# The feed-forward weights' copy within DRAM, in three parts behind groups of moves

## The chip, the cores and the metric

The kernel runs on one core of a Trainium2 chip. The metric is the device time of one execution in microseconds (us). The core has a matrix engine (TensorE, PE), a vector engine (VectorE, DVE), a scalar engine (ScalarE, ACT), GpSimd (POOL) and SyncE (SP), which here only issues DMAs. The engines run their own instruction streams in order and meet by semaphores. All DMAs of this kernel are issued by SyncE and go to one queue on 16 DMA engines.

## What is computed

A transformer block over 8 sequences of 512 rows of width 256, in f32. Cut to what matters:

```
h = layernorm(x) * ln_scale + ln_bias
c_q, c_kv = h @ w_down_q.T, h @ w_down_kv.T              # width 128 each
q, k, v = c_q @ w_up_q.T, c_kv @ w_up_k.T, c_kv @ w_up_v.T   # 16 heads of 64
q, k = rope(q), rope(k)
a = softmax(q k^T / 8) v
x1 = layernorm(x + a @ w_out.T + x)
g = silu(x1 @ w1.T * s1) * (x1 @ w2.T * s2)              # 1024 wide
g = gelu(g @ h1.T * sh1); g = gelu(g @ h2.T * sh2)
out = layernorm(x1 + g @ w3.T * s3)
```

The reference also takes a top-k of the scores, which its result drops.

## The kernel before

There are two stages. The attention of all 8 sequences comes first; its results go to DRAM (`x1_dram`). Then the feed-forward network runs over the 8 sequences, with its weights (22528 columns of 128 rows, f32) resident in SBUF. Matrix products keep f32 precision by splitting an operand in a high and a low part.

Each engine's program is written as a `prologue`, a `body(0)`, a loop over `body(b)` for b = 1 to 6 and a `body(7)`. The text calls them sequences 0 to 7. The order of work in a body is written out by hand: tables say at which place between the heads' steps an engine does its share of the other work (the layer norm `ln`, the products `hT`, `c`, `qk`, `v`, the output product). Within body b the work of the next sequence is prepared: xn, its layer norm `ln1` on VectorE, and first groups of q and k.

The path of q and k: TensorE makes them for a group g of four heads; ScalarE copies them to `rq`; GpSimd multiplies with cos and sin (lines 385, 386) and combines the products into `rm` (391, 392); ScalarE writes the high part of `hl` (line 764) and GpSimd the low part (402); SyncE then moves each head's rows from `hl` to `q_st` (line 413) or `k_st` (line 416), in groups of 16 DMAs, `moves(b, w, g)`, w = 0 for q and 1 for k. Before ScalarE writes `hl` again it waits for the landing of the group that was moved out of it (`placed`). TensorE's scores read `q_st` and `k_st`.

SyncE's other DMAs in a body are: the load of x for the next sequence's layer norm into `xn` (line 431), loads of the weights in three pieces into the same `xn` (line 481), by which VectorE looks whether the weights have low bits, the store of x1 and the load of `xr`. Besides, a copy of the weights within DRAM, `wf` to `w_dram`, is made, one eighth (128 x 2816, 1408 KB) in each body (line 496). The feed-forward stage reads its weights from `w_dram`, behind a wait on `w_copied` in `load_weights`, when the last scores have been made. SyncE's stream is in order: what stands behind a wait for GpSimd's rotated heads waits too.

Of the kernel before, what the change touches and what calls it, by code (L numbers as in the profile page):

```python
# [36 lines left out]
NB, S, D = 8, 512, 256  # L37
# [105 lines left out]
WF_AT, WF_COLS = [], 0  # L143
# [64 lines left out]
def build(nc, x, w_dn, w_upq, w_upk, w_upv, w_o, ln_sb, rope, wf, s1, s2, sh1, sh2, s3, out):  # L208
    x1_dram = nc.dram_tensor("x1_dram", (NB, P, TT * D), F32, kind="Internal").ap()
    w_dram = nc.dram_tensor("w_dram", (P, WF_COLS), F32, kind="Internal").ap()  # L210
    with ExitStack() as keep:
        def sem(name):
            return keep.enter_context(nc.semaphore(name))
# [101 lines left out]
        w_copied = sem("w_copied")  # L315
# [29 lines left out]
        wf_v = wf.rearrange("p (b n) -> b p n", b=NB)  # L345
        w_copy_v = w_dram.rearrange("p (b n) -> b p n", b=NB)
# [58 lines left out]
        def attention_sync(sp):  # L405
            def move_head(w, slot, parts, j, signal):

                for e in range(2):
                    for half in range(2):
                        r0 = 64 * half + 32 * e  # L410
                        rows = parts[32 * j:32 * j + 32, e].rearrange("r a s -> r (a s)").bitcast(F32)
                        if w == 0:
                            sp.dma_start(q_st[r0:r0 + 32, slot, :].bitcast(F32),  # L413
                                         rows[:, half * S:(half + 1) * S]).then_inc(signal, 16)
                        else:
                            sp.dma_start(k_st[r0:r0 + 32, slot].rearrange("r a s -> r (a s)").bitcast(F32),  # L416
                                         rows).then_inc(signal, 16)

            def moves(b, w, g):

                sp.wait_ge(rope_lo, 2 * NG * b + (2 * g + w + 1))
                if not isinstance(b, int) or NG * b + g > 1:
                    sp.wait_ge(s_ready, 2 * GH * (NG * b + g + 1) - 4 * GH)
                for j in range(GH):
                    move_head(w, GH * (g % 2) + j, hl, j, placed[w][g % 2])

            def load_xn(b):  # L430
                sp.dma_start(xn[:], x_v[b]).then_inc(xn_loaded, 16)

            def load_xr(b):
                sp.dma_start(xr[:], x_v[b]).then_inc(xr_loaded, 16)

            def prologue():
# [23 lines left out]
                for j in range(GH):  # L460
                    move_head(0, GH + j, hl_1, j, placed[0][1])

            def load_w(parts):
                for i in parts:
                    at, cols = WF_AT[i]
                    sp.dma_start(w_r[:, at:at + cols].bitcast(F32), w_dram[:, at:at + cols]).then_inc(wf_loaded[i], 16)

            def store_x1(b):

                sp.wait_ge(ln2_chain, LN_STEPS * (b + 1))  # L470
                sp.dma_start(x1_v[b], xr[:]).then_inc(x1_stored, 16)

            def load_look(b, i, last):
                if i == 0 and not last:

                    sp.wait_ge(done["hT"], DT * b + 2 * DT)
                else:

                    sp.wait_ge(chunk_seen, LOOKS * b + (2 * i + 1))
                width = CHECKS[i]  # L480
                sp.dma_start(xn[:].rearrange("p t d -> p (t d)")[:, 0:width],
                             wf_v[b][:, 1024 * i:1024 * i + width]).then_inc(chunk_loaded, 16)

            def load_network():

                sp.wait_ge(rope_mul, 4 * NG * NB)
                sp.dma_start(xf[0][:], x1_v[0]).then_inc(xf_loaded[0], 16)

                sp.wait_ge(done["c"], 2 * NB)
                sp.dma_start(xf[1][:], x1_v[1]).then_inc(xf_loaded[1], 16)  # L490
                for i, s in enumerate((s1, s2, sh1, sh2)):
                    sp.dma_start(sc[:, i, :], s).then_inc(sc_loaded, 16)
                sp.dma_start(s3_sb[:], s3).then_inc(sc_loaded, 16)

            def body(b, first=False, last=False):
                sp.dma_start(w_copy_v[b], wf_v[b]).then_inc(w_copied, 16)
                if not first and not last:

                    sp.wait_ge(chunk_seen, LOOKS * b + 1)
                    load_xn(b + 1)  # L500
                moves(b, 1, 1)
                moves(b, 0, 2)
                moves(b, 1, 2)
                moves(b, 0, 3)
                load_look(b, 0, last)
                moves(b, 1, 3)
                if last:
                    load_network()
                if not first:
                    store_x1(b - 1)  # L510
                load_look(b, 1, last)
                if not last:
                    moves(b + 1, 0, 0)
                load_look(b, 2, last)
                if not first:

                    sp.wait_ge(x1_stored, 16 * b)
                    load_xr(b)
                if not last:
                    moves(b + 1, 1, 0)  # L520
                if not last:
                    moves(b + 1, 0, 1)

            def load_weights():

                sp.wait_ge(w_copied, 16 * NB)

                sp.wait_ge(s_ready, 2 * H * NB)
                load_w((0, 1, 2))

                sp.wait_ge(pv_done, TT * H * NB)
                load_w((3, 4))

            seqs(sp, body, prologue)
            load_weights()


# [843 lines left out]
        @block.sync  # L1381
        def _(sp):
            attention_sync(sp)
            network_sync(sp)
# [61 lines left out]
```

## Time and profile before

| | us |
|---|---|
| runs | 1842.66, 1845.84, 3458.32; median 1845.84 |
| the profiled execution | 1840.43 |
| its span | 1838.2 |
| TensorE busy | 1721.1 (94%) |
| VectorE busy | 1204.0 (65%) |
| ScalarE busy | 1231.2 (67%) |
| GpSimd busy | 704.7 (38%) |

The page of the profile lists the busy time of each engine, the chain of work that ended last, groups of instructions and DMA issues with the median time from issue to landing. The attention takes about the first 1200 us of the span, the network the rest. The copy (8 issues, 1408 KB each) lies in the attention alone. Besides the page the trace can be asked for an engine's timeline, for the chain in a window, for sums over stretches and for the DMAs issued in a window.

### The profile page before, as it was taken

How to read it: one execution, taken by the hardware profiler on the slowest of the kernel's cores; microseconds unless marked ns; L12 is line 12 of the kernel's file. 1: busy time of each engine (PE TensorE's matmuls, PEld its weight loads, DVE VectorE, ACT ScalarE, POOL GpSimd, SP SyncE). 2: the span in 40 equal slices, each digit the busy share in tenths (PEclk: the TensorE clock that was granted, in tenths of full speed). 3: DMA queues.
4: the chain of work that ended last, by engine and by line, in shares of the span. 5: the costliest groups of instructions: out<-in, count | busy, mean ns of one | idle time of the engine just before them, and what ended most of it. 6: DMA issues, size and time to landing. Idle time of an engine off the chain costs nothing.

```text
span 1838.2 us, 28820 instructions
## 1 busy us (share of the span) xinstructions
PE 1721.1 (94%) x8513; PEld 1381.7 (75%) x8513; DVE 1204.0 (65%) x2082; ACT 1231.2 (67%) x2494; POOL 704.7 (38%) x500
## 2 busy tenths in 40 slices
PE   5699999999999999989989988999999999999997
PEld 3477767767767767767767866888888888888886
DVE  6578789799799789799799778524242433334142
ACT  3588789788888889889879887534344443534342
POOL 2566666667666667657666661000000000000000
PEclk9899999999999999999999999999999999999999
DMA  5544546536436435545545544600000000000000
GB/s 164 136 111 105 134 94 147 130 89 154 127 89 152 129 92 139 135 99 134 137 101 127 132 104 113 252 12 1 24 24 1 23 0 23 0 23 11 12 12 12
DMA packets 72321, 160.92 MB, mean 88 GB/s; under 512 B 18576, under 2 KB 32144, under 8 KB 70544
## 3 DMA queue, kind: packets, MB, share of 16 engines
q1 hardware_dynamic: 72208, 159.74, 33.6%
q14 instruction: 82, 0.67, 0.1%
q8 instruction: 31, 0.51, 0.1%
HBM read 50.61 MB, written 19.92 MB: 38 GB/s over the span
## 4 chain that ended last, share of the span: by engine, by line
PE 54%; POOL 12%; issue 12%; DVE 10%; SPq 5%; ACT 3%; DMA 2%; DVEq 0%; POOLq 0%; ACTq 0%
PE bank L1207 32%; PE ps_s L619 4%; PE ps_t L632 4%; SPq L413 3%; PE bank_y L1207 3%; POOL hl L402 3%; POOL rm L386 3%; DVE pt_lo L869 3%; PE ps_v L645 3%; PE ps_v L646 2%; SPq L416 2%; PE ps_m L591 2%; DVE negmax L863 2%; POOL ua L1065 2%; POOL rm L385 2%
## 5 line engine op out<-in xcount | busy, mean ns | idle before, releaser
L869 DVE TENSOR_TENSOR pt_lo<-ps_t,pt_hi 128x512 fp32r<-128x512 f32 x512 | 336.8, 684 | 57.5 <-ACT pt_hi L741 55.7
L732 ACT ACTIVATE ex<-ps_s,negmax 128x512 f32<-128x512 f32 x512 | 348.4, 694 | 28.8 <-DVE negmax L863 28.2
L863 DVE TENSOR_REDUCE negmax<-ps_s 128x2 f32<-128x1024 f32 x256 | 311.2, 1216 | 72.9 <-PE ps_s L619 59.8
L741 ACT ACTIVATE pt_hi<-ps_t 128x512 fp32r<-128x512 f32 x512 | 293.1, 600 | 60.1 <-PE ps_t L632 46.5
L632 PE MATMUL ps_t<-ident,ex 128*128 128x128 f32 x2048 | 294.3, 274 | 18.7 <-DVE pt_lo L869 17.9
L632 PEld LDWEIGHTS ps_t<-ident,ex 128*128 128x128 f32 x2048 | 246.3, 141 | 78.2 <-DVE pt_lo L869 30.7
L619 PE MATMUL ps_s<-k_st,q_st 128*128 128x512 f32 x1024 | 294.3, 410 | 6.4 <-DMA k_st<-v_st 5.2
L645 PE MATMUL ps_v<-pt_hi,v_st 128*128 128x512 f32 x512 | 238.8, 466 | 42.2 <-DVE pt_lo L869 40.3
L1313 ACT ACTIVATE whole<-bank,sc 128x512 f32<-128x512 f32 x128 | 87.8, 686 | 249.9 <-PE bank L1207 249.8
L1207 PE MATMUL bank<-act_b,w_r 128*128 128x512 f32 x1024 | 233.4, 389 | 0.0
L1207 PE MATMUL bank<-act_a,w_r 128*128 128x512 f32 x1024 | 233.4, 389 | 0.0
L402 POOL TENSOR_TENSOR hl<-rm,hl 128x1024 fp32r<-128x1024 f32 x61 | 145.4, 2384 | 203.1 <-ACT hl L764 203.1
L1207 PEld LDWEIGHTS bank<-act_a,w_r 128*128 128x128 f32 x1024 | 192.2, 188 | 39.9
L1207 PEld LDWEIGHTS bank<-act_b,w_r 128*128 128x128 f32 x1024 | 192.2, 188 | 39.9
L619 PEld LDWEIGHTS ps_s<-k_st,q_st 128*128 128x128 f32 x1024 | 187.7, 192 | 42.9 <-issue 7.5
L1340 DVE TENSOR_TENSOR act_a<-whole,act_a 128x512 fp32r<-128x512 f32 x128 | 88.0, 687 | 188.6 <-ACT act_a L1292 187.8
L646 PE MATMUL ps_v<-pt_lo,v_st 128*128 128x512 f32 x512 | 204.2, 399 | 0.0
L385 POOL TENSOR_TENSOR rm<-rq,cs 128x512 f32<-128x512 f32 x122 | 161.3, 1322 | 102.9 <-ACT rq L786 70.9
L645 PEld LDWEIGHTS ps_v<-pt_hi,v_st 128*128 128x128 f32 x512 | 97.2, 190 | 95.7 <-DVE pt_lo L869 84.6
L386 POOL TENSOR_TENSOR rm<-rq,cs 128x512 f32<-128x512 f32 x122 | 162.3, 1330 | 0.0
L1065 POOL TENSOR_TENSOR ua<-ua,ub 128x512 f32<-128x512 f32 x64 | 82.2, 1285 | 143.7 <-ACT ub L749 143.7
L1340 DVE TENSOR_TENSOR act_b<-whole,act_b 128x512 fp32r<-128x512 f32 x64 | 43.5, 690 | 136.1 <-ACT act_b L1292 136.1
(151 smaller groups left out, 2466.5 us busy)
## 6 DMA issues: line engine op xcount, KB each, us to landing
k_st<-hl SPq DMA_DIRECT2D x496, 128.0 KB, 2.4
q_st<-hl SPq DMA_DIRECT2D x496, 64.0 KB, 2.0
w_dram<-wf SPq DMA_DIRECT2D x8, 1408.0 KB, 6.4
xn<-wf SPq DMA_DIRECT2D x16, 512.0 KB, 4.1
w_r<-w_dram SPq DMA_DIRECT2D x2, 4096.0 KB, 16.1
xn<-x SPq DMA_DIRECT2D x8, 512.0 KB, 6.8
xr<-x SPq DMA_DIRECT2D x8, 512.0 KB, 4.2
x_dram<-xr SPq DMA_DIRECT2D x8, 512.0 KB, 3.0
```

The lines of the kernel that those rows point to most:

```text
L385: ops.tensor_tensor(rm[:, 2 * e, :], rq[:, e, :], (cos, sin)[e], ALU.mult)
L386: ops.tensor_tensor(rm[:, 2 * e + 1, :], rq[:, e, :], (sin, cos)[e], ALU.mult).then_inc(rope_mul, 1)
L402: ops.tensor_tensor(hl[:, :, 1, :], rm[:, 0:2, :], hl[:, :, 0, :].bitcast(F32), ALU.subtract).then_inc(rope_lo, 1)
L619: ins = nc.tensor.matmul(ps_s[:, t, :], q_st[:, slot, t * P:(t + 1) * P], k_st[:, slot, part, :], start=part == 0, stop=part == 1)
L632: ins = nc.tensor.transpose(ps_t[:, kt % 2, t * P:(t + 1) * P], ex[:, h % 2, t, kt * P:(kt + 1) * P], ident[:])
L645: nc.tensor.matmul(ps_v[:], v_st[:, kt, h, :], pt_hi[:, kt % 2, :], start=kt == 0, stop=False)
L646: nc.tensor.matmul(ps_v[:], v_st[:, kt, h, :], pt_lo[:, kt % 2, :], start=False, stop=kt == TT - 1).then_inc(pv_done, 1)
L732: nc.scalar.activation(ex[:, h % 2, t, :], ps_s[:, t, :], ACT.Exp, bias=negmax[:, h % 2, t:t + 1], accum_out=rsum[:, h, t:t + 1]).then_inc ...
L741: nc.scalar.activation(pt_hi[:, kt % 2, :], ps_t[:, kt % 2, :], ACT.Copy).then_inc(pt_hi_done, 1)
L863: nc.vector.tensor_reduce(negmax[:, h % 2, 2 * pair:2 * pair + 2], ps_s[:, 2 * pair:2 * pair + 2, :], AX.X, ALU.max, negate=True).then_inc ...
L869: nc.vector.tensor_tensor(pt_lo[:, kt % 2, :], ps_t[:, kt % 2, :], pt_hi[:, kt % 2, :].bitcast(F32), ALU.subtract).then_inc(pt_lo_done, 1)
L1207: ins = nc.tensor.matmul(dst, w, xp, start=k + part == 0, stop=k + part == k_tiles)
```

## The change

The one copy at the head of each body goes. In its place three copies of 1024, 1024 and 768 columns are made, the first behind `moves(b, 1, 1)`, the second behind `moves(b, 0, 2)`, the third behind `moves(b, 1, 2)`. The semaphore count awaited before the weights are loaded is three times as large.

```diff
+            def copy_w(b, i):
+                first, past = 1024 * i, min(1024 * i + 1024, WF_COLS // NB)
+                sp.dma_start(w_copy_v[b][:, first:past], wf_v[b][:, first:past]).then_inc(w_copied, 16)
+
...
             def body(b, first=False, last=False):
-                sp.dma_start(w_copy_v[b], wf_v[b]).then_inc(w_copied, 16)
                 if not first and not last:
 
                     sp.wait_ge(chunk_seen, LOOKS * b + 1)
                     load_xn(b + 1)
                 moves(b, 1, 1)
+                copy_w(b, 0)
                 moves(b, 0, 2)
+                copy_w(b, 1)
                 moves(b, 1, 2)
+                copy_w(b, 2)
                 moves(b, 0, 3)
...
-                sp.wait_ge(w_copied, 16 * NB)
+                sp.wait_ge(w_copied, 3 * 16 * NB)
```

In SyncE's stream, the difference at the end of the prologue and in body 0 (`q_st<-at` is the prologue's last group of moves):

```order
 L413 DMA q_st<-at 32x512 x16
-L496 DMA w_dram<-wf 128x2816
 L416 DMA k_st<-hl 32x1024 x16
+L465 DMA w_dram<-wf 128x1024
 L413 DMA q_st<-hl 32x512 x16
+L465 DMA w_dram<-wf 128x1024
 L416 DMA k_st<-hl 32x1024 x16
+L465 DMA w_dram<-wf 128x768
 L413 DMA q_st<-hl 32x512 x16
```

The k moves now follow the q moves directly, and the parts of the copy stand one behind each of the next three groups.

At the head of the loop's body, where the load of xn stands (ISA rows are register work and waits):

```order
 L354 ISA
-L496 DMA w_dram<-wf 128x2816
-L499 ISA
 L431 ISA
 L431 DMA xn<-x 128x4x256
```

The load of xn is now the first DMA of the body. Further down in the same body:

```order
 L416 DMA k_st<-hl 32x1024 x16
+L465 ISA
+L465 DMA w_dram<-wf 128x1024
 L424 REGISTER_ALU
 L426 ISA
 L413 DMA q_st<-hl 32x512 x16
+L465 ISA
+L465 DMA w_dram<-wf 128x1024
 L424 REGISTER_ALU
 L416 DMA k_st<-hl 32x1024 x16
```

Each part stands between the last of 16 moves and the wait that opens the next group.

## Rows read from the trace of the kernel before

**Rows 1.** Page, part 1: busy us of each engine, share of span, instructions.

```profile
PE 1721.1 (94%) x8513; PEld 1381.7 (75%) x8513; DVE 1204.0 (65%) x2082; ACT 1231.2 (67%) x2494; POOL 704.7 (38%) x500
```

**Rows 2.** Busy time by stretch (length, engines with counts, clock, DMA, GB/s), sequences 1-4.

```profile
194.59:336.66 142.07, 132.66 (x698) 104.91 (x697) 118.82 (x196) 117.66 (x259) 90.86 (x65) 0.99 0.49 122
336.66:475.74 139.08, 130.74 (x695) 103.10 (x694) 120.01 (x196) 117.56 (x258) 90.58 (x64) 1.00 0.50 123
475.74:614.76 139.02, 131.28 (x697) 103.56 (x696) 120.04 (x196) 118.05 (x260) 91.02 (x64) 1.00 0.50 123
614.76:755.47 140.71, 133.00 (x698) 104.82 (x697) 120.32 (x196) 118.03 (x259) 91.12 (x64) 0.99 0.50 122
```

**Rows 3.** Chain of waits (start us, us, what), head of sequence 1.

```profile
194.59 0.62 SPq L496
195.53 7.87 DMA xn<-x
```

**Rows 4.** Timeline of VectorE (start, us, ..., idle before): first layer norm step, sequences 1, 2, 3, 6.

```profile
203.42 1.40 DVE L171 BATCH_NORM_STATS2 ln_st<-xn 128x6 f32<-128x256 f32 x4 [2.88 <-DMA xn<-x]
...
344.43 1.40 DVE L171 BATCH_NORM_STATS2 ln_st<-xn 128x6 f32<-128x256 f32 x4 [0.56 <-DMA xn<-x]
...
483.51 1.40 DVE L171 BATCH_NORM_STATS2 ln_st<-xn 128x6 f32<-128x256 f32 x4
...
902.95 1.41 DVE L171 BATCH_NORM_STATS2 ln_st<-xn 128x6 f32<-128x256 f32 x4 [0.28 <-DMA xn<-x]
```

**Rows 5.** Busy time by stretch, behind the wait in sequence 1.

```profile
208.00:212.00 4.00, 4.00 (x14) 2.86 (x13) 2.42 (x4) 2.01 (x5) 1.11 (x1) 0.57 0.69 151
```

**Rows 6.** Chain of waits, sequence 0: the copy's issue and the last k move.

```profile
58.86 0.60 SPq L496
...
70.04 3.95 DMA k_st<-hl
```

**Rows 7.** Timelines of ScalarE and of GpSimd, sequence 0.

```profile
74.07 1.06 ACT L764 ACTIVATE hl<-rm 128x1024 fp32r<-128x1024 f32 x1 [6.36 <-DMA k_st<-hl]
...
63.62 1.29 POOL L392 TENSOR_TENSOR rm<-rm 128x512 f32<-128x512 f32 x1
```

**Rows 8.** DMA issues (count, KB each, median us to landing); landing of line 431's loads.

```profile
w_dram<-wf SPq DMA_DIRECT2D x8, 1408.0 KB, 6.4
...
DMA to landing us min/median/max: 3.8/6.8/7.9
```

**Rows 9.** DMA issues of single k moves: issued 59.6, at 352.7, at 141.0.

```profile
k_st<-hl SPq DMA_DIRECT2D x1, 128.0 KB, 7.0
...
k_st<-hl SPq DMA_DIRECT2D x1, 128.0 KB, 2.4
...
k_st<-hl SPq DMA_DIRECT2D x1, 128.0 KB, 3.2
```

**Rows 10.** Timeline of SyncE (start, us, ..., count): groups of moves, sequences 0 and 2.

```profile
59.51 11.11 SPq L416 DMA_DIRECT2D k_st<-hl  x16
77.58 10.01 SPq L413 DMA_DIRECT2D q_st<-hl  x16
...
342.78 10.08 SPq L416 DMA_DIRECT2D k_st<-hl  x16
359.24 10.01 SPq L413 DMA_DIRECT2D q_st<-hl  x16
377.32 10.04 SPq L416 DMA_DIRECT2D k_st<-hl  x16
393.52 10.01 SPq L413 DMA_DIRECT2D q_st<-hl  x16
```

**Rows 11.** Timeline of ScalarE: writing hl in sequences 2 and 7.

```profile
355.58 1.06 ACT L764 ACTIVATE hl<-rm 128x1024 fp32r<-128x1024 f32 x1
...
389.76 1.08 ACT L764 ACTIVATE hl<-rm 128x1024 fp32r<-128x1024 f32 x1
...
1052.31 1.06 ACT L764 ACTIVATE hl<-rm 128x1024 fp32r<-128x1024 f32 x1 [0.57 <-DMA k_st<-hl]
```

## The prediction

> **What bounds the kernel now.** I read the page first: of 1838.2 us TensorE is busy 94%, VectorE 65%, ScalarE 67% [rows 1]. No queue is near its limit by those shares, so any gain from a transfer must come out of single waits. The table by stretches, cut at the issue of each sequence's copy, then gives the length of a sequence in the loop: 142.07, 139.08, 139.02 and 140.71 us for sequences 1 to 4, the first being sequence 0 [rows 2]. The undisturbed length is 139.0; sequence 1 loses 3.0 us and sequence 4 loses 1.7 us. The chain of waits says where sequence 1 loses it: it runs through SyncE's issue of the copy at 194.59, then through the load of xn, issued at 195.53, whose 7.87 us end in the first step of the layer norm [rows 3]. The timeline of VectorE shows the same wait as idle time before that step: 2.88 us in sequence 1, 0.56 in sequence 2, none in sequence 3, 0.28 in sequence 6 [rows 4]. Behind the first of them TensorE starves and its granted clock is 0.57 on average in 208 to 212 us, so part of those 4 us ran at the lower level (1.2 GHz of 2.4) [rows 5]. In the first sequence there is another wait. SyncE issues without a pause, the copy takes 0.60 us of it at 58.86 (the next move starts at 59.51), and the last of the k moves behind it takes 3.95 us to land [rows 6]. ScalarE, which may overwrite hl only then, stands for 6.36 us until 74.07, although GpSimd had its input ready at 64.9 (63.62 + 1.29) [rows 7].
>
> **The change, part by part.**
>
> *The copy taken off the head of a sequence.* In the loop the load of xn starts one copy issue sooner, 195.53 - 194.59 = 0.94 us [rows 3], and has no copy ahead of it on the same queue. Alone, this load lands in 3.8 us; the median with the copy ahead is 6.8, and the copy itself takes 6.4 [rows 8]. It should land 6.8 - 3.8 + 0.9 = 3.9 us sooner. The wait is worth less than that, as only what VectorE really stood idle comes back: 2.88 + 0.56 + 0.28 = 3.7 us over the loop [rows 4]; the largest of them, 2.88, is still under 3.9. Sequence 1 being 3.0 us longer than sequence 3 [rows 2] says that such idle time does reach the end, and nearly one for one. With the starvation gone, the low clock of [rows 5] should go too, but its price is inside those 3.0 us. So: -3.7 us, at least -1 (if another wait of the same engines absorbs it), at most -4.5.
>
> *The copy taken from between q's and k's moves in the first sequence.* There is no slack on SyncE there. The 16 k moves start 59.51 - 58.86 = 0.65 us sooner. The first of them, behind the copy, took 7.0 us to land, an ordinary last one 2.4 [rows 9], the last one of this group 3.95 [rows 6]; without a backlog of the copy it should be back at 2.4, another 1.55 us. ScalarE's stall of 6.36 us is long enough to give up all 2.2 and GpSimd's input is there, so all engines start 2.2 us sooner: -2.2 us. Bounds: -0.65 if the slow landing has another cause, -3.3 if the group's 11.1 us of issue also fall to the usual 10.0 [rows 6, 10].
>
> *The three parts, put behind moves.* 24 issues in place of 8, each some 0.6 us at the copy's rate [rows 6], so 16 more, 10 us on SyncE. What hides them: after each of the three groups SyncE waits for GpSimd's next rotated heads. In sequence 2 the groups end at 352.9, 369.3 and 387.4 and the next begin at 359.24, 377.32 and 393.52, gaps of 6.4, 8.1 and 6.2 us; the next issue never comes later, even with loop arithmetic of some 0.3 us. The first sequence has 7.0 us (70.6 to 77.58) [rows 10]. Were that cover gone, it would be up to 0.9 us for each of 24 places, 22 us. Nothing waits for the copy itself before the feed-forward weights are read, long after. Each part is 512 or 384 KB; a load of xn of 512 KB lands in 3.8 us [rows 8], so it is out of the engines before the next group. I cost the issues at 0.
>
> *What the parts may disturb.* The last move of the group in front is still in flight when the part is issued, 0.1 us behind it. ScalarE writes hl anew when that move has landed: in sequence 2 it does so at 355.58, the last issue having begun 0.6 before the group's end, at 352.3, and landed at 352.3 + 2.4 = 354.7; and at 389.76 against 386.8 + 2.4 = 389.2. So slack is 0.9 and 0.6 us, and in the last sequence it already waits 0.57 us [rows 9 to 11]. A queue works in order, and what comes behind a move in the trace mostly leaves it alone: bounds are 0, and 0.8 us a place, from the one last k move that a load of xn followed at once and that landed in 3.2 us instead of 2.4 [rows 9]. That would cost next to nothing where slack is 0.9, 0.2 us where it is 0.6, 0.8 twice in the last sequence: 0 to 3 us. I take 0, since that 3.2 belongs to a group that was slow to issue too.
>
> The Trainium skill (DMA: Bandwidth & Descriptors, Rules for kernel authors) speaks against the change: it advises to coalesce many small transfers into one large, and the same page puts a fixed cost of about 2 us on each DMA (Anatomy of one DMA). By it, as an estimate, 16 more transfers in series would add some 32 us; the trace shows no one waiting for any of these transfers, which is why the sum doesn't hold this term.
>
> *Sum.* -3.7 - 2.2 = -5.9 us, bounds -1.6 + 3 = +1.4 and -4.5 - 3.3 = -7.8. The profiled execution (1840.4 us, of them 1838.2 span) becomes 1834.5. The median before is 1845.8 and the lowest run 1842.7, 5.4 and 2.3 us above it; the same distances give 1839.9 and 1836.8. I forecast 1837.5 us.
>
> **The rivals.**
>
> *No change (within some 2 us).* Removed idle time turns into the next wait: VectorE would stand a moment later for ScalarE's pt_hi, in front of these very steps it does so anyway. For it: stalls of 0.56 us are lost in the length of sequence 2 (139.08 against 139.02) [rows 2, 4]. Against it: the 3.0 us of sequence 1 and the 6.36 us stall, which no other work fills. Also a low clock as in [rows 5] can come where it wasn't: sequence 4 is 1.7 us longer with no stall for xn. Time: 1842 to 1847.
>
> *Slower: the last moves land late.* If a part competes with the move ahead of it rather than following it, the move's landing is stretched in the proportion in which the k moves behind the whole copy were, 7.0 - 2.4 = 4.6 us for 1408 KB [rows 8, 9]. A part of 512 KB gives 1.7 us, one of 384 KB 1.25. Less the slack of 0.9 and 0.6 this is 0.8 and 0.65 us, about 1.5 us a sequence, 12 in all, as ScalarE sits on the path: 12 - 5.9 = +6 us, 1849. It decides from a landing of 3.3 us for the last k move of the first group. Against it: k moves with a load close behind in the trace show 0.8 more at worst.
>
> *A loop closed by the load.* If the period of 139.0 is itself set by moves, load, layer norm and rotation in a ring, each of six loads would give back up to its 3.9 us, -23 us, 1820. For it: the chain passes the load in sequences 1 and 2. Against it: in sequence 3 VectorE goes to the layer norm with no idle time at all [rows 4], and the sequence is still 139.02.
>
> **How the numbers follow.** Forecast 0.58, no change 0.22, late landings 0.13, closed loop 0.05, and 0.02 for anything else. A change can be told from none at about 2%, 37 us, which none of these cases reaches: faster 0.01, same 0.97, slower 0.02 (the lost cover of SyncE together with late landings at all places). The range takes in the forecast with both bounds and the no-change case, and one fall of the clock (1.7 us) more or less: 1831 to 1846.
>
> **What would show it.** In the profile after, the load of xn in the loop lands in about 4 us and no idle time stands before the layer norm's first step; sequence 1 is near 139.0 us long. ScalarE's stall in the first sequence is about 4.2 us and ends near 71.9. The three groups of moves start at the same distances as before, and ScalarE's idle time before hl for DMAs stays under 1 us a sequence. It is wrong if that last one grows in every sequence, or if the span stays though both stalls are gone.

## The result and the profile after

| | before | after |
|---|---|---|
| runs | 1839.2 to 1848.1 us | 1833.4 to 1839.5 us |
| median | 1844.3 us | 1835.3 us |
| profiled execution, its span | 1840.4, 1838.2 us | 1839.5, 1837.3 us |

Before, one execution of 3458.32 us is left out of the range; the median counts it and is 1842.8 us without it. The ratio is 0.9947, 95% interval 0.9929 to 0.9965, which of 1844.3 us is 9.8 us faster (6.5 to 13.1), 0.5%. It is estimated from the single executions and is not the quotient of the two medians, which differ by 9.0 us. The gain is under the 2% from which a change counts here, though clear of zero. The profiled execution of the changed kernel was its slowest: its span is only 0.9 us below the one of before. So the profile must be read wait by wait, not by its end.

The load of xn in the loop, from the row of landings of line 431 and from VectorE's timeline in sequences 1, 2 and 3:

```profile
DMA to landing us min/median/max: 3.8/4.1/4.8
...
199.63 1.40 DVE L171 BATCH_NORM_STATS2 ln_st<-xn 128x6 f32<-128x256 f32 x4
...
339.94 1.39 DVE L171 BATCH_NORM_STATS2 ln_st<-xn 128x6 f32<-128x256 f32 x4
...
480.47 1.39 DVE L171 BATCH_NORM_STATS2 ln_st<-xn 128x6 f32<-128x256 f32 x4
```

The load lands in 4.1 us instead of 6.8 [rows 8], and all the idle time of [rows 4] is gone. In sequence 0, SyncE's timeline shows the group of k moves, the chain of waits the last of them, and ScalarE's timeline the wait for it:

```profile
59.45 10.43 SPq L416 DMA_DIRECT2D k_st<-hl  x16
```

```profile
69.37 2.38 DMA k_st<-hl
```

```profile
71.83 1.06 ACT L770 ACTIVATE hl<-rm 128x1024 fp32r<-128x1024 f32 x1 [3.80 <-DMA k_st<-hl]
212.07 1.06 ACT L770 ACTIVATE hl<-rm 128x1024 fp32r<-128x1024 f32 x1 [1.16 <-DMA k_st<-hl]
1066.36 1.06 ACT L770 ACTIVATE hl<-rm 128x1024 fp32r<-128x1024 f32 x1 [3.20 <-DMA q_st<-hl]
```

ScalarE goes on at 71.83 instead of 74.07 [rows 7], 2.24 us sooner. Of this the landing gives 1.57 us (2.38 instead of 3.95 [rows 6]) and the group's issue 0.68 (10.43 instead of 11.11 [rows 10]). The group itself starts only 0.06 us sooner (59.45 against 59.51), because the moves ahead of it ended later in this execution. The other two rows are what this execution gave back: 1.16 us in sequence 1 and 3.20 in sequence 7, where before it waited 0.93 us at the same place. The groups of moves in sequence 2 start 15.8 and 18.1 us apart, with the parts issued in between (timeline of SyncE); before it was 16.5 and 18.1 [rows 10]:

```profile
338.93 10.04 SPq L416 DMA_DIRECT2D k_st<-hl  x16
354.74 10.04 SPq L413 DMA_DIRECT2D q_st<-hl  x16
372.80 10.04 SPq L416 DMA_DIRECT2D k_st<-hl  x16
```

Busy time by stretch, cut at the issues of the load of xn (columns as in [rows 2]), sequences 1 to 5:

```profile
193.72:332.99 139.27, 131.53 (x702) 104.03 (x700) 119.95 (x196) 118.11 (x259) 91.20 (x65) 1.00 0.52 124
332.99:472.77 139.78, 131.62 (x692) 103.96 (x691) 119.85 (x196) 116.92 (x256) 90.01 (x64) 0.99 0.51 123
472.77:611.83 139.06, 131.23 (x698) 103.55 (x697) 120.11 (x196) 118.03 (x258) 91.08 (x64) 1.00 0.51 123
611.83:751.21 139.38, 131.19 (x698) 103.61 (x697) 120.11 (x196) 117.90 (x259) 91.07 (x64) 1.00 0.51 123
751.21:892.03 140.82, 132.88 (x698) 104.91 (x697) 120.30 (x196) 118.00 (x259) 91.04 (x64) 0.99 0.50 122
```

Sequence 1 takes 139.27 us instead of 142.07 [rows 2]: its stall is out. Sequence 5 takes 140.82, 1.8 us more than sequence 3, with no wait for xn. Its TensorE ran for a while at the lower level (busy time by stretch):

```profile
784.00:789.00 5.00, 3.19 (x15) 2.19 (x14) 4.58 (x7) 2.51 (x6) 1.44 (x2) 0.99 0.45 128
789.00:793.00 4.00, 4.00 (x19) 3.46 (x18) 2.03 (x2) 2.19 (x5) 3.45 (x2) 0.58 0.00 0
```

The same stretch one sequence earlier was just as thinly filled and was not followed by a fall (the sequence is 139.38 us long):

```profile
645.00:650.00 5.00, 3.17 (x17) 2.21 (x15) 4.33 (x7) 2.70 (x6) 1.20 (x1) 1.00 0.44 118
```

### The profile page after: what moved, and what is told of

It reads as the page before. It is cut to its first block, busy times and chain, and to the rows that moved or that the text cites. A ratio compares the mean times of both kernels' runs of the same rounds, so it can differ in the third digit from the quotient of the medians.

```text
span 1837.3 us, 28860 instructions
## 1 busy us (share of the span) xinstructions
PE 1722.2 (94%) x8513; PEld 1383.5 (75%) x8513; DVE 1206.9 (66%) x2082; ACT 1231.7 (67%) x2494; POOL 704.3 (38%) x500
## 4 chain that ended last, share of the span: by engine, by line
PE 55%; POOL 14%; issue 13%; DVE 10%; SPq 4%; ACT 3%; DMA 1%; DVEq 0%; POOLq 0%; ACTq 0%
PE bank L1213 32%; PE ps_s L625 4%; PE ps_t L638 4%; PE bank_y L1213 3%; POOL rm L386 3%; POOL hl L402 3%; PE ps_v L651 3%; DVE pt_lo L875 3%; SPq L416 3%; PE ps_v L652 2%; PE ps_m L597 2%; POOL rm L385 2%; POOL ua L1071 2%; POOL rm L392 2%; PE ps_m L584 2%
## 5 line engine op out<-in xcount | busy, mean ns | idle before, releaser
L638 PE MATMUL ps_t<-ident,ex 128*128 128x128 f32 x2048 | 295.0, 275 | 18.1 <-DVE pt_lo L875 17.2
```

What stands on the lines that cost most here:

```text
L638: ins = nc.tensor.transpose(ps_t[:, kt % 2, t * P:(t + 1) * P], ex[:, h % 2, t, kt * P:(kt + 1) * P], ident[:])
```

## The experiments

Times are medians. The ratio is to the kernel before on the same chip, with its 95% interval. A gain in microseconds beside a ratio is that ratio's share of the median of before. It can differ from the difference of the medians, which is given where it bears on the reading. The semaphore count awaited before the weights are loaded is changed to match each edit and is left out of the cuts.

**Sequence 0 only** (e2). The parts in sequence 0, the whole copy at the head elsewhere.

```diff
+                if not first:
+                    sp.dma_start(w_copy_v[b], wf_v[b]).then_inc(w_copied, 16)
...
+                if first:
+                    copy_w(b, 0)
```

> Three parts behind the moves in sequence 0 only; sequences 1 to 7 keep the whole copy at their head. If the two removed stalls are the gain (theory): ScalarE's wait in sequence 0 falls from 6.4 to about 4 us, the load of xn in the loop still lands in about 6.8 us with VectorE idle about 3 us before it in sequence 1 at least; time -2.2 us. If everything comes from the load of xn (rival): 0. If the split itself costs (late landings): up to +1.

Measured: 0.9988 (0.9976 to 1.0000), -2.2 us; the medians differ by 0.8. ScalarE's wait in sequence 0 was 3.79 us, as the theory said. VectorE's wait for xn stayed, though with 2.07 us in sequence 1 it was shorter than the 3 expected (0.74 in sequence 2). The interval ends at zero, so the time alone shows little. In this kernel's sequence 7, where no part stands behind any move, the last q move of a group still landed late (DMA issues of that single move, then the ordinary one of the same group in the kernel before):

```profile
q_st<-hl SPq DMA_DIRECT2D x1, 64.0 KB, 3.6
```

```profile
q_st<-hl SPq DMA_DIRECT2D x1, 64.0 KB, 2.0
```

So a last move can land late with no part behind it.

**The loop only** (e3). The reverse: the whole copy at the head of sequence 0, parts in 1 to 7.

```diff
+                if first:
+                    sp.dma_start(w_copy_v[b], wf_v[b]).then_inc(w_copied, 16)
...
+                if not first:
+                    copy_w(b, 0)
```

> The whole copy at the head of sequence 0, three parts in sequences 1 to 7. Theory: ScalarE's wait in sequence 0 stays at 6.4 us with a last k move landing in about 4 us; no idle time before the layer norm in the loop; time -3.7 us, less what late landings of the last move take (1.2 and 3.2 us in the profile of the change). Rival, closed loop: more than -6 us here, with each of sequences 2 to 6 shorter than 139.0. Rival, late landings: a positive time, with a wait of ScalarE for a landing in most sequences.

Measured: 0.9972 (0.9960 to 0.9984), -5.2 us; the medians differ by 3.7. ScalarE waited 6.14 us in sequence 0, VectorE nowhere in the loop. The closed loop had given more than 6 us with each of sequences 2 to 6 under 139.0. Counted from one issue of the load of xn to the next (SyncE's timeline), sequences 2 and 5 did take 138.18 and 138.95 us, but 3 and 4 took 140.85 and 140.53, with a low clock for a while in each. The interval ends at 7.4 us, far from the 23 of a closed loop. The halves, -2.2 and -5.2, add up to -7.4, inside the interval of the change.

**Load of xn ahead of the whole copy** (e5). The copy stays whole at the head.

```diff
-                sp.dma_start(w_copy_v[b], wf_v[b]).then_inc(w_copied, 16)
                 if not first and not last:
 
                     sp.wait_ge(chunk_seen, LOOKS * b + 1)
                     load_xn(b + 1)
+                sp.dma_start(w_copy_v[b], wf_v[b]).then_inc(w_copied, 16)
                 moves(b, 1, 1)
```

> The whole copy stays at the head, but the load of xn is issued ahead of it. Theory: the load lands in about 4 us, VectorE's idle time before the layer norm is gone in all sequences, sequence 0 is as before (wait of 6.4 us): -3.7 us, like the loop alone. Rival (the copy beside the k moves is what costs in the loop): sequence 1 remains at 142 us, time as before.

Measured: 0.9977 (0.9967 to 0.9987), -4.2 us; the medians differ by 3.4. The load landed in 3.9 us in the median, VectorE waited nowhere in the loop, ScalarE 6.40 us in sequence 0. The loop's gain is thus the order of two DMAs, not where or how finely the copy is cut.

**The whole copy behind the second group** (e4).

```diff
-                sp.dma_start(w_copy_v[b], wf_v[b]).then_inc(w_copied, 16)
...
                 moves(b, 0, 2)
+                sp.dma_start(w_copy_v[b], wf_v[b]).then_inc(w_copied, 16)
                 moves(b, 1, 2)
```

> The copy whole, not split, behind the second group of moves (q of group 2), where ScalarE has some 3 us until it needs the last landing and SyncE has the longest gap, 8 us. Theory (the place counts, the split doesn't): both stalls go as in the change, -6 us and as fast as the change or 1 to 2 us faster. Rival (parts are needed because a whole copy of 6.4 us delays a last landing or the next group's first moves): q's last landing at 5 us or more in most sequences, ScalarE waits about 1 us a sequence, and time is about as before.

Measured: 0.9952 (0.9935 to 0.9969), -8.8 us (the medians differ by 7.5), 1834.2 us; the change again, on another chip, gave 0.9949 and 1835.2. No gain from the split can be seen. ScalarE's waits for landings in the whole attention, from the list of waits of this kernel (total, times, longest):

```profile
ACT hl L764 <- DMA k_st<-hl: 4.8, 3, 3.5
ACT hl L764 <- DMA q_st<-hl: 0.9, 1, 0.9
```

**The whole copy behind the first group** (e9), the tightest gap.

```diff
-                sp.dma_start(w_copy_v[b], wf_v[b]).then_inc(w_copied, 16)
...
                 moves(b, 1, 1)
+                sp.dma_start(w_copy_v[b], wf_v[b]).then_inc(w_copied, 16)
                 moves(b, 0, 2)
```

> The copy whole behind the first group of k moves, the tightest of the three places: 6.4 us of copy and 0.9 us of issue and arithmetic in a gap of 6 to 7 us. Theory (the gaps and not the size decide): the following q group starts at most 0.5 us late, its first moves land late but its last ones on time: within 2 us of the change. Rival (that is why it had to be split): q's group lands late as a whole, ScalarE waits in most sequences, +5 us against the change.

Measured: 0.9958 (0.9944 to 0.9971), -7.7 us, 1837.5 us: the interval overlaps that of the change. In sequence 2 the copy was issued at 347.44 and the next group began at 352.95, 15.8 us behind the group ahead of it, as in the kernel after. The copy took 6.3 us to land in the median, so it still ran beside that group's first moves, yet the group's last move landed in 2.0 us, the usual time. Only in sequence 7 did the last move of this group land late, in 3.5 us, as in e2, where no copy stands directly in front of it.

**The copy at the head made twice** (e6), the second time into another DRAM tensor.

```diff
                 sp.dma_start(w_copy_v[b], wf_v[b]).then_inc(w_copied, 16)
+                sp.dma_start(w_twice_v[b], wf_v[b]).then_inc(w_copied, 16)
...
```

> The kernel before with the copy at the head of each sequence made twice, the second time into a second DRAM tensor. Theory (the load of xn behind the copy is what VectorE waits for): the load lands about 7 us later (13 to 14 us), VectorE's idle time before the layer norm becomes about 10 us in sequence 1 and 7 in each of the other five, some 40 us in the loop, and 2 more in sequence 0: +35 to +45 us. Rival (the wait for the load is absorbed by other waits): under +10 us.

Measured: 1.0279 (1.0263 to 1.0294), +51 us, beyond the 35 to 45 expected. The load landed in 12.0 us in the median, and VectorE waited (its timeline, sequences 1 to 3):

```profile
212.49 1.40 DVE L171 BATCH_NORM_STATS2 ln_st<-xn 128x6 f32<-128x256 f32 x4 [8.28 <-DMA xn<-x]
...
361.39 1.41 DVE L171 BATCH_NORM_STATS2 ln_st<-xn 128x6 f32<-128x256 f32 x4 [6.44 <-DMA xn<-x]
...
510.00 1.40 DVE L171 BATCH_NORM_STATS2 ln_st<-xn 128x6 f32<-128x256 f32 x4 [5.41 <-DMA xn<-x]
```

The six waits of the loop sum to 38.6 us (8.28, 6.44, 5.41, 5.99, 6.38, 6.14), 34.9 more than the 3.7 of before. ScalarE waited 8.50 us in sequence 0, 2.1 more. Together 37, and the kernel lost 51: idle time in front of this layer norm costs more than its own length, here 1.4 times as much. The mean granted clock of the execution fell from 0.987 to 0.973. After each of the six waits TensorE's clock fell to its lower level within a few microseconds, and in five of the six sequences again some 30 us later.

**Each part made twice** (e7), the dose test on the other side.

```diff
                 copy_w(b, 0)
+                copy_w(b, 0, w_twice_v)
...
```

The same is done behind `copy_w(b, 1)` and `copy_w(b, 2)`.

> The changed kernel with each of the three parts made twice, the second into a second DRAM tensor. Theory (parts are hidden in SyncE's gaps, late last landings are not theirs): ScalarE's waits for landings stay under 3 us a sequence; the second part still runs when the next group begins, at most 1 us a place: 0 to +8 us against the change. Rival (parts stretch the landing in front of them): twice the bytes, so k landings of 3 us or more in all sequences and +10 to +25 us against the change.

Measured: 0.9961 (0.9946 to 0.9976), -7.2 us, 1836.7 us. The interval overlaps that of the change, with twice the bytes and 48 issues in place of 24; a cost of a few microseconds can't be told from none. ScalarE's waits for landings did not grow (the list of waits of this kernel):

```profile
ACT hl L775 <- DMA k_st<-hl: 5.2, 3, 3.4
ACT hl L775 <- DMA q_st<-hl: 2.5, 1, 2.5
```

The parts cost nothing that can be measured where they stand, and the rival of late landings falls: it had expected 10 to 25 us more.

**The change again** (e0).

> The changed kernel as it is, once more on another chip, because its first measurement (-9.8 us) was 4 us more than the sum of the removed stalls (-5.9) while its profile showed only -0.9. Theory (the sum is right, the rest is the random place and number of clock falls of 1.7 us each): -6 to -8 us. Rival (a gain that the profile doesn't show): -10 us again.

Measured: 0.9949 (0.9933 to 0.9966), -9.4 us, 1835.2 us; the profiled execution 1835.0, span 1832.7, ScalarE's wait in sequence 7 this time 0.93 us, as in the kernel before. The number is nearer to the rival's, a gain that the profile doesn't show; its interval (6.3 to 12.4 us) holds both.

**The kernel before again, twice** (e11, e12). No edit.

> The kernel before, one more profiled execution, since its timed executions (median 1842 to 1845 us) lie above the profiled one (1840.4). Theory: other executions stand longer for the load of xn and have more clock falls than the one profiled: more than 3.7 us of VectorE's idle time for the load in the loop, or more falls outside sequence 0 than the two seen. Rival: the same waits as before, and the difference lies in the feed-forward stage or outside the span.

> The kernel before, a third profiled execution, with the same expectations as the second: the sum of VectorE's idle time before the layer norm's first step in the loop (3.7 us in the first profile), and the number of clock falls in sequences 1 to 7 (2 in the first profile) tell how far executions of one kernel differ.

Measured: 1842.4 and 1844.5 us, spans 1839.9 and 1842.0. VectorE's idle time for xn in the loop was 3.0 and 3.7 us, as in the first profile. But the clock fell more often: in sequences 1 to 7, up to 1100 us, 2 times in the first profile, 3 in the second, 4 in the third, against 2 in both profiles of the change. Three of the four of the third (busy time by stretch):

```profile
209.00:213.00 4.00, 3.90 (x13) 2.82 (x11) 2.35 (x3) 1.93 (x4) 0.97 (x1) 0.58 0.67 147
376.00:380.00 4.00, 4.00 (x19) 3.48 (x18) 2.02 (x2) 2.25 (x4) 3.22 (x2) 0.57 0.00 0
656.00:660.00 4.00, 4.00 (x19) 3.39 (x17) 1.73 (x2) 2.18 (x4) 3.12 (x2) 0.57 0.00 0
```

The profiles of all kernels here let the count be taken over 13 executions (e6 aside), by whether VectorE still waits for xn. A fall is a short stretch in which the granted clock is at its lower level. A sequence is counted from one issue of the load of xn to the next:

| | waits for xn (before, e11, e12, e2) | no wait (the change, e0, e3, e4, e5, e7, e8, e9, e10) |
|---|---|---|
| sequence 1, us | 142.1 to 142.8 | 138.4 to 139.4 |
| falls of the clock in sequence 1 | 1 in each of 4 | none in 9 |
| falls from sequence 1 to 1100 us | 2, 3, 4, 4 | 2 in seven, 3 in two |
| sequences 1 to 5 together, us | 700.1 to 703.1, mean 701.1 | 695.9 to 698.3, mean 697.1 |

Sequence 1 by stretch, in e11 and e2, where VectorE waits, and in e0 and e5, where it does not; the mean granted clock is the third number from the end:

```profile
196.51:338.75 142.24, 132.31 (x693) 104.19 (x691) 119.03 (x194) 116.93 (x256) 91.20 (x64) 0.99 0.49 121
193.57:336.39 142.82, 133.08 (x698) 104.88 (x696) 120.25 (x196) 117.58 (x258) 91.19 (x64) 0.99 0.49 121
193.24:332.05 138.81, 131.44 (x701) 103.83 (x698) 119.81 (x196) 117.81 (x258) 91.19 (x64) 1.00 0.52 124
194.74:333.76 139.02, 131.83 (x703) 104.28 (x701) 119.62 (x197) 118.30 (x259) 91.49 (x65) 1.00 0.50 124
```

So the wait in sequence 1 brings one fall with it, right behind it in two of the four profiles and some 30 us later in the other two. The later falls come as often without the wait (20 in nine profiles) as with it (9 in four).

**Half of the q moves behind the k moves in sequence 0** (e8 on e4, e10 on the change). ScalarE's 3.8 us in sequence 0 are left because SyncE has 32 moves to issue, of which ScalarE needs the k half.

```diff
-                for j in range(GH):
+                for j in (0, 1):
                     move_head(0, GH + j, hl_1, j, placed[0][1])
...
                 moves(b, 1, 1)
+                if first:
+                    for j in (2, 3):
+                        move_head(0, GH + j, hl_1, j, placed[0][1])
```

> The whole copy behind the second group (as in e4) and, in sequence 0, half of the 16 q moves of group 1 issued behind the 16 k moves of group 1 instead of ahead of them. Theory (in sequence 0 ScalarE waits for SyncE to issue 32 moves one by one, of which it needs only the k moves landed): the k moves end about 5 us sooner and ScalarE's wait of 3.5 us before hl goes: 3 us faster than e4. Rival (another engine or the scores of head 4 then wait): as e4, or slower.

> The changed kernel (three parts) with half of the 16 q moves of group 1 in sequence 0 issued behind the k moves. Theory: the two edits are independent, so ScalarE's wait of 3.8 us in sequence 0 goes and this is 3 us faster than the change, as fast as e8 within 1.5 us. Rival (the parts and the q moves meet in one gap): as the change.

Measured: e8 0.9929 (0.9916 to 0.9943), 1832.7 us, by ratio 4 us below e4 on another chip, where 3 were expected; e10 0.9929 (0.9913 to 0.9944), 1831.7 us, 3.5 us below the change on the same chip (medians). ScalarE, in e8, no longer waits (its timeline):

```profile
69.01 1.06 ACT L767 ACTIVATE hl<-rm 128x1024 fp32r<-128x1024 f32 x1
```

This is the fastest version found: 0.7% under the kernel before.

## Why the prediction came out as it did

The time, 1835.3 us, lies in the range and 2.2 us below the forecast; "within 2%" holds. The sum, -5.9 us, is smaller than what was measured (-9.8 and -9.4, each 6.3 at least). That 1837.5 came so near is in part luck: it was chosen within the 1836.8 to 1839.9 of the sum, and it lies 8.3 us below the median of 1845.8 then known, where the sum has 5.9. That median rested on three executions, one of them the 3458.32.

- *The load of xn.* Right in mechanism: landing 4.1 us (3.8 was assumed), idle time gone, sequence 1 at 139.27. e5 shows it alone, e6 by dose. The size, -3.7 us, came out near (-5.2 with 2.9 to 7.4 in e3, -4.2 with 2.4 to 6.1 in e5, and 4.0 between the mean sums of sequences 1 to 5 in the table), but not by the steps that led to it. The step that missed is "the low clock of [rows 5] should go too, but its price is inside those 3.0 us". Sequence 1 is 3.6 us longer with the wait than without (means 142.46 and 138.83). About 1.7 us of it is the fall (140.71 against 139.02 [rows 2]), so some 1.9, as an estimate, are left for waits of 2.1 to 2.9 us. The term thus took the wait for more than it was worth and the fall for nothing, and the two errors nearly cancel. The "undisturbed length" of 139.0 was too long as well: without the wait sequence 2 takes 137.8 to 138.5 us where no fall comes, against 139.08 before [rows 2], so its wait of 0.56 us was not absorbed, which the rival of no change had counted on.
- *Sequence 0.* -2.2 us was predicted and 2.24 seen at 71.83, but this agreement is luck. The 0.65 us of an earlier start did not come in this pair (0.06). In its place came 0.68 of a faster issue of the group, which the sum held at nothing and only its bound allowed for. Over all profiles the group's issue takes 11.07 to 11.41 us with the copy ahead (before, e3, e5, e11, e12) and 10.41 to 10.44 without (the change, e0, e2, e4, e7, e9), its last landing 3.5 to 3.95 against 2.3 to 2.4, and ScalarE goes on at 74.5 against 71.6 us in the mean. The stall gives 2.9 us and not 2.2; the missing 0.7 is the faster issue. How much reaches the end is less sure: e2 gives -2.2 with an interval that ends at zero, and in the profile after 1.3 us of it was lost soon (the third group of SyncE's moves starts 2.2 us sooner than before, 94.05 against 96.29, the fourth 0.9, 113.06 against 113.95).
- *Issues of the parts at 0.* Right as far as can be measured; e7 puts another 24 on top at no cost that can be told from noise.
- *What the parts may disturb, at 0.* The forecast held, though last moves did land late in single places (3.7 and 3.8 us in the profile after). The bound of 0.8 us a place was too low for such a landing. ScalarE's idle time before hl did not stay under 1 us a sequence, as "What would show it" had it: it was 1.16 us in sequence 1 and 3.20 in sequence 7. e2 and the third profile of before have landings of 3.6 and 3.8 us with no part behind, and in e0 the wait in sequence 7 was 0.93 us. What makes them late was not found.
- *The rule to coalesce.* Three parts take 4.0, 4.0 and 3.5 us to land, 5.1 more than the 6.4 of the whole copy, so each added transfer has a price of its own, some 2.5 us, but nobody waits for it. The whole copy in the right place (e4) is as fast as three parts, and the estimate of 32 us did not come. The Trainium skill's advice to coalesce small transfers (DMA: Bandwidth & Descriptors, Rules for kernel authors) agrees with the landings, and the time does not show it. The fixed cost of about 2 us stands there, in the section on the anatomy of one DMA, for DMAs that GpSimd issues; here SyncE issues all of them.
- *Rivals.* No change: it had the number of the profiled pair and not of the runs. Slower by late landings: fell with e7. Closed loop: fell with e3 and e5, 23 us being far outside both intervals.

Read from the traces, the terms are some 4.0 us in the loop and 2.9 in sequence 0, -6.9 in all where the sum had -5.9. The two measured values are 2.5 to 3 us beyond, inside their intervals, and this rest is open. The clock may hold part of it: on the chip of e0 the mean granted clock was 0.9855 over the 11 executions of before and 0.9872 over the 6 of the change. As an estimate that is 0.0017 of 1840 us, some 3 us, 1.5 more than the one fall in sequence 1.

## What to carry to other kernels

Where a load lands later behind another transfer of its queue (here in 6.8 us instead of 3.9), a transfer that nobody waits for belongs behind the one that someone does wait for, ideally where its issuer stands idle. Splitting it was then not needed here. Where timed runs of one kernel scatter over 10 us and the profile is one of them, a forecast from a single profile prices its stalls with what the clock happened to do in that one. A second profile of the same kernel is worth more than a finer reading of the first, and an agreement with one pair of profiles can be luck. An issuer that sends dozens of small moves one by one should send first those whose landing frees a buffer.

## What the runs showed of the hardware

- The granted clock of TensorE fell to its lower level (mean 0.57 to 0.58 over 4 us) at the same place of a sequence again and again, once seen to follow a stretch in which TensorE was busy 3.2 of 5 us (784 to 789 us in the profile after), but only in some sequences: at 652 us in one execution, at 376, 656 and 936 in another, at 369 and 789 in a third. In one execution these are a whole number of 140 us apart. Each costs about 1.7 us.
- In sequence 1 a fall came in each of 4 profiles in which VectorE waited 2.1 to 2.9 us for xn, and in none of the 9 in which it did not.
- A load of 512 KB took 3.9 us alone, 6.9 behind one copy of 1408 KB within DRAM and 12.0 behind two.
- The 16 k moves of sequence 0 took 11.1 to 11.4 us to issue behind such a copy and 10.4 without.
